# Delta stage: the second head's key products, masks and decay products in the second third of a step

**Profile.** How to read it: one execution, slowest core, us unless ns; L and a number is a source line. 1 busy time by engine, 2 the same in 40 slices (tenths; PEclk the granted TensorE clock), 3 DMA queues, 4 the chain that set the end, 5 groups by cost and what they waited for, 6 DMA issues and landing times. The chain is left out here.

```text
span 959.9 us, 16202 instructions; the slowest of 8 cores (954.3 to 959.9 us)
## 1 busy us (share of the span) xinstructions
PE 849.1 (88%) x4826; PEld 682.4 (71%) x4826; DVE 612.9 (64%) x1291; ACT 572.4 (60%) x1276; POOL 516.1 (54%) x754
## 2 busy tenths in 40 slices
PE   4975999999959999766899999999999999989668
PEld 2433777777747888534788889888888888878556
DVE  3533455555535988466888787888978788755111
ACT  2855555555426666457676868768586676744332
POOL 0012555544413866123978787786878778786000
PEclk8977999999969999987999999999999999999659
DMA  5202245111013221061100101010010110000000
GB/s 158 62 1 72 89 175 213 46 45 45 1 36 95 73 71 49 1 179 57 51 22 5 49 23 62 24 62 1 24 61 25 61 34 2 10 4 1 1 0 12
DMA packets 20133, 48.05 MB, mean 50 GB/s; under 512 B 4656, under 2 KB 7856, under 8 KB 19152
## 3 DMA queue, kind: packets, MB, share of 16 engines
q1 hardware_dynamic: 20048, 47.02, 15.4%
HBM read 46.68 MB, written 0.33 MB: 49 GB/s over the span
## 5 line engine op out<-in xcount | busy, mean ns | idle before, releaser
L2065 POOL TENSOR_TENSOR dl_kq<-dl_kq,dl_dec 128x256 f32<-128x256 f32 x112 | 81.7, 729 | 70.1 <-PE dl_k L1537 70.1
L1537 PE MATMUL dl_k<-dl_kq,dl_ks 128*128 128x128 f32 (+1 forms) x896 | 110.2, 275 | 3.0 <-POOL dl_ks L2068 2.0
L1537 PEld LDWEIGHTS dl_k<-dl_kq,dl_ks 128*128 128x128 f32 x896 | 106.2, 191 | 4.8 <-issue 2.7
L1502 PE MATMUL dl_a<-XN_part,dl_w_part 128*128 128x512 f32 (+2 forms) x384 | 84.1, 357 | 8.5 <-DVE dl_yq L1872 5.1
L793 POOL TENSOR_TENSOR att_prob<-att_prob,att_inv 128x128 f32<-128x128 f32 (+1 forms) x64 | 45.5, 719 | 66.6 <-DVE att_inv L822 66.6
L2068 POOL TENSOR_TENSOR dl_ks<-dl_ks,dl_dec 128x256 f32<-128x256 f32 x112 | 80.8, 721 | 0.0
L1779 ACT ACTIVATE dl_z<-dl_t 64x128 f32<-64x128 f32 x192 | 52.0, 271 | 36.3 <-PE dl_t L1563 32.7
L1502 PEld LDWEIGHTS dl_a<-XN_part,dl_w_part 128*128 128x128 f32 x384 | 59.5, 193 | 18.4 <-DVE dl_yq L1872 7.1
L1951 DVE TENSOR_TENSOR dl_tm<-dl_tm,dl_t 128x256 f32<-128x256 f32 x112 | 46.0, 415 | 37.5 <-PE dl_t L1572 36.4
L1155 POOL TENSOR_TENSOR moe_up_part<-moe_up,moe_up_part 128x512 fp32r<-128x512 f32 x25 | 35.5, 1422 | 57.8 <-ACT moe_up_part L1097 57.8
L1563 PEld LDWEIGHTS dl_t<-dl_tm,dl_mt 128*128 128x128 f32 x384 | 47.4, 190 | 21.0 <-issue 14.1
(11 more groups left out here) (268 smaller groups left out, 2294.2 us busy)
## 6 DMA issues: line engine op xcount, KB each, us to landing
dw_proj<-in_delta_w SPq DMA_DIRECT2D x8, 1152.0 KB, 5.7
att_w<-in_attn_w SPq DMA_DIRECT2D x16, 512.0 KB, 4.6
moe_up<-in_ff_up SPq DMA_DIRECT2D x5, 1024.0 KB, 6.9
dl_beta<-beta_rows SPq DMA_DIRECT2D x16, 256.0 KB, 3.4
moe_down<-in_ff_down SPq DMA_DIRECT2D x5, 512.0 KB, 8.0
dw_out<-in_delta_w SPq DMA_DIRECT2D x8, 256.0 KB, 5.4
moe_share<-route_rows SPq DMA_DIRECT2D x8, 256.0 KB, 3.4
moe_up<-in_ff_up SPq DMA_DIRECT2D x1, 1280.0 KB, 7.6
```

Of the source, the lines that this page charges most:

```text
L1502: mm = nc.tensor.matmul(out[:, 0:width], w_parts[w][:, b, (KC * m + c) * P:(KC * m + c + 1) * P], rhs(x, c), start=n == 0, stop=n == len(p ...
L1537: mm = nc.tensor.matmul(bank_k[b][:, c * CH:c * CH + reads * HALF], ks[p][:, at], second, start=True, stop=True)
L2065: nc.gpsimd.tensor_tensor(halves_of(keys, 1), halves_of(keys, 1), bcast(d[:, :, 0], 2, half), ALU.mult).then_inc(b_kd.sem, 1)
```

**Starting point.**

| | before |
|---|---|
| median of 3 runs | 961.91 us (959.16 to 1005.29) |
| profiled execution: its own time | 961.71 us |
| its span on the slowest core (core 1) | 959.9 us |
| TensorE matmuls busy | 849.1 us (88%) |
| VectorE busy | 612.9 us (64%) |
| ScalarE busy | 572.4 us (60%) |
| GpSimd busy | 516.1 us (54%) |
| key products (L1537), 896 of them | 110.2 us, 275 ns each |

**Task.**

```python
q = _short_conv(x @ Wq, conv_q)
k = _short_conv(x @ Wk, conv_k)
v = _short_conv(x @ Wv, conv_v)
...
q = _l2norm(q.reshape(B, T, H, Dk))
k = _l2norm(k.reshape(B, T, H, Dk))
...
def step(S, inp):
    q_t, k_t, v_t, ge_t, b_t = inp
    S = S * ge_t[..., None]
    kv = jnp.einsum('bhk,bhkv->bhv', k_t, S)
    upd = (v_t - kv) * b_t[..., None]
    S = S + jnp.einsum('bhk,bhv->bhkv', k_t, upd)
    o_t = jnp.einsum('bhk,bhkv->bhv', q_t, S) * scale
    return (S, o_t)
```

**Change tried.** In part B, the loop over the two heads (`b`) of a pair ran whole in the first third of a step (k = 0) on TensorE, VectorE and GpSimd. Now head 0 is taken in the first third and head 1 in the second. On TensorE, head 1's eight key products so stand in front of the level products of the second third; on VectorE, head 1's masks come behind part A's second third; on GpSimd, head 1's decay products come behind part A's first and second thirds.

```diff
--- before.py
+++ after.py
@@ -1513,29 +1513,28 @@
 
             def Bp(i, s, k):
                 p = i % 2
-                if k == 0 and s <= LEVELS:
-
-                    for b in range(PB):
-                        n = 2 * s + b
+                if k < PB and s <= LEVELS:
+                    b = k
+                    n = 2 * s + b
+                    if s == 0:
+                        pe.wait_ge(*a_ks.at(i, b + 1))
+                        pe.wait_ge(*a_nrm.at(i, b + 1))
+                        pe.wait_ge(*b_got.at(i - 1, 2 * LEVELS + b + 1))
+                    else:
+                        pe.wait_ge(*b_kd.at(i, n - 1))
+                        pe.wait_ge(*b_qd.at(i, n - 1))
+                        if s >= 2:
+                            pe.wait_ge(*b_ks.at(i, n - 3))
+                        pe.wait_ge(*b_got.at(i, n - 1))
+                    for c in range(OC0 if s == 0 else 0, NC_):
+                        at = slice(b * T + c * CH, b * T + (c + 1) * CH)
                         if s == 0:
-                            pe.wait_ge(*a_ks.at(i, b + 1))
-                            pe.wait_ge(*a_nrm.at(i, b + 1))
-                            pe.wait_ge(*b_got.at(i - 1, 2 * LEVELS + b + 1))
-                        else:
-                            pe.wait_ge(*b_kd.at(i, n - 1))
-                            pe.wait_ge(*b_qd.at(i, n - 1))
-                            if s >= 2:
-                                pe.wait_ge(*b_ks.at(i, n - 3))
-                            pe.wait_ge(*b_got.at(i, n - 1))
-                        for c in range(OC0 if s == 0 else 0, NC_):
-                            at = slice(b * T + c * CH, b * T + (c + 1) * CH)
-                            if s == 0:
-                                mm = nc.tensor.matmul(bank_k[b][:, c * CH:(c + 1) * CH], ks[p][:, at], kq[p][:, 1, at], start=True, stop=True)
-                                continue
-                            reads = 2 if c >= OC0 else 1
-                            second = kq[p][:, 0:reads, at].rearrange("p m (n two h) -> p m n two h", two=2, h=1 << s - 1)[:, :, :, 1, :]
-                            mm = nc.tensor.matmul(bank_k[b][:, c * CH:c * CH + reads * HALF], ks[p][:, at], second, start=True, stop=True)
-                        mm.then_inc(b_kk.sem, 1)
+                            mm = nc.tensor.matmul(bank_k[b][:, c * CH:(c + 1) * CH], ks[p][:, at], kq[p][:, 1, at], start=True, stop=True)
+                            continue
+                        reads = 2 if c >= OC0 else 1
+                        second = kq[p][:, 0:reads, at].rearrange("p m (n two h) -> p m n two h", two=2, h=1 << s - 1)[:, :, :, 1, :]
+                        mm = nc.tensor.matmul(bank_k[b][:, c * CH:c * CH + reads * HALF], ks[p][:, at], second, start=True, stop=True)
+                    mm.then_inc(b_kk.sem, 1)
                 l = s - 2
                 if k == 0 and l >= 1:
 
@@ -1908,8 +1907,8 @@
             def Bp(i, s, k):
                 p = i % 2
                 l = s - 1
-                if k == 0 and s <= LEVELS:
-                    for b in range(PB):
+                if k < PB and s <= LEVELS:
+                    for b in (k,):
                         dve.wait_ge(*b_kk.at(i, 2 * s + b + 1))
                         if s == 0:
 
```

**Estimate beforehand.** The prediction took TensorE as the bound, busy 49.38 of 52.00 us, with only its idle time to win or lose. It summed 8.4 + 2 - 7, about 3 us gained, to 958 us, range 949 to 966.

**After the run.** Change in run time: +1.3%.

| | before | after |
|---|---|---|
| median | 961.6 us | 974.6 us |
| ratio | | 1.0131 (95% interval 1.0117 to 1.0145) |
| profiled execution, span of its slowest core | 959.9 us (core 1) | 973.3 us (core 0) |
| span of the median core, median of the runs | 956.3 us | 965.8 us |
| slowest core above the median core, median of the runs | 2.6 us | 6.1 us |

The change made the kernel 13 us (1.3%) slower. The last two rows split these 13 us: the typical core grew by 9.5 us, and the slowest core stands 3.5 us further above it. They have different causes. The two rows on spans take the kernel before from the 20 executions beside the first four experiments.

The account below looks back on a forecast made before the run.

Parts of the forecast that it names:

- a gain of 10.4 us: TensorE's waits for ScalarE's copies filled, up to 8.4 us, plus 2 us for an earlier convolution of the second third.
- a loss of 7 us: TensorE waits 0.98 us longer for VectorE, counted once per pair of heads: about 7 us over eight pairs.
- The gain at ScalarE's copies: Eight moved key products fill TensorE's wait between the transposes and the level products: up to 8.4 us gained.
- both waits that would grow: TensorE's waits for the state (0.29 us) and the convolution (0.26 us), each said to last 0.98 us longer.
- VectorE's lag is the same in either order: At the state and convolution waits: the reason for counting only one delay of 0.98 us per pair of heads.
- The prediction's own way to the other side: Two full delays of 0.98 us in each of eight pairs, 15.7 us, against 8.4 us gained: about 969 us.
- The convolution's gain: On VectorE the second head's mask moves behind the second third's convolution, which TensorE awaits: 2 us gained.
- late masks and decay products don't matter: A level's masks and the decay products are used one step later, so their lateness should not show.

Follow-up runs that it names:

- the first four experiments: TensorE's steps 2, 3 put back: 967.4 us; only these moved: 969.4; these put back on all engines: 962.3; masks and decay products moved, TensorE as before: 962.6.

**Why the prediction was wrong.**

The prediction was 958 us with a range of 949 to 966 us, from a gain of 10.4 us against a loss of 7 us; the kernel took 974.6 us, 13 us more than before. The main cause of the measured outcome is that in steps 2 and 3 of each pair of heads TensorE waits for VectorE, and the eight key products of head 1, about 1 us of matmuls, were moved from in front of these waits to behind them. With only these two steps moved, the span of the median core (the median of the eight cores' spans) went from 956.3 to 965.4 us, and with all eight it is 965.8 us; with TensorE's products of these two steps alone put back it is 958.0 us.

Two terms of the sum failed: the gain, counted as 10.4 us, came to nothing, and the loss, counted as 7 us, was 9.1 us of the median core. The gain is by far the larger part of the error; the loss is what made the kernel slower.

- **The gain at ScalarE's copies was taken in full, and nothing of it was left.** The prediction took TensorE's wait for ScalarE's copies of the transposes, 8.4 us, as time that the moved products can fill. That is the step that failed by most. The wait fell by 3.0 us, to 5.4 us, and a new wait took as much back. Both heads' key products had covered the time in which VectorE prepares `dl_t` for the transposes; with one head's alone in front, the transposes wait: 5.5 us in all where it was 1.1 us. With the move made in every step but 2 and 3, so with these gains and without the main loss, the median core took 956.6 us, against 956.3 us before.
- **Why so little of that wait could be filled.** A part of it is due to ScalarE's own queue: in the kernel before the transposes ended at 600.60 us, but ScalarE's copies of them began at 602.02 us, behind a decay and a weight copy with no idle time between. At six of the 18 waits the copies began 1.15 to 1.43 us after the transposes had ended, and at none of the 18 did ScalarE stand idle just ahead of them. The timeline of ScalarE before:

```profile
600.88 0.72 ACT L1754 ACTIVATE dl_dec<-dl_soft,dl_nega 128x512 f32<-128x512 f32 x1
601.50 0.61 ACT L1660 ACTIVATE dl_w_part<-dw_proj 128x512 fp32r<-128x512 f32 x1
602.02 0.64 ACT L1766 ACTIVATE dl_ts<-dl_t 128x256 f32<-128x256 f32 x2
```

- **The loss was counted once a pair, and it comes at two waits.** The prediction named both waits that would grow, for the state (0.29 us) and for the convolution (0.26 us), each by 0.98 us, and then took one for each pair, 7 us in all (eight times 0.98 us would be 7.8 us), on the ground that VectorE's lag is the same in either order. The lag is indeed the same: VectorE needs 7.15 us for the stretch up to the state's copy, and 7.16 us before. But both waits grew. With only steps 2 and 3 moved, in each of six pairs on core 5, the wait for the state went from 0.3 to 1.2 us, and a single wait of 1.3 us for the convolution stands where two of 0.3 us stood. Between the two grown waits TensorE has no idle time in which to make up the first. So the waits grew by some 1.6 us a pair, and these two steps alone cost the median core 9.1 us. The prediction's own way to the other side had two full delays a pair, but against the full gain, and so came to only 969 us, which its range up to 966 us left out.
- **The clock was not thought of.** In the kernel with only steps 2 and 3 moved, the granted clock fell to 0.50 for about 6 us in the first pair on five of eight cores, beside a wait of 1.79 us for the convolution. These cores needed 2.5 us more for seven pairs than the other three.
- **The convolution's gain came and was lost again.** The 2 us counted for it, since a mask no longer stands in front of it, did come when the masks and decay products alone were moved: the wait for `dl_vc` fell from 5.7 to 3.9 us. But TensorE's key products then waited 3.3 us for the late masks. In the changed kernel, with the loss of step 3 in it, the waits for convolutions (`dl_vc` and `dl_yq`) went from 9.1 to 11.4 us.
- **That late masks and decay products don't matter was nearly right:** moved alone, with TensorE as before, the kernel took 962.6 us, 0.2% above before. Their lateness does show, in those 3.3 us.
- **Steps 4 to 7 gained nothing.** With them moved besides steps 2 and 3, the median core took 968.9 us, 3.5 us more. On core 5 the wait for ScalarE's copies fell from 9.0 to 5.4 us and that for `dl_t` rose from 1.7 to 5.4 us, which cancel. In the profiled runs the seven pairs of the median core took 407.9 and 409.8 us, so at most 2 of the 3.5 us lie there; where they come from stays open.
- **The slowest core was not thought of.** 3.5 of the 13 us are excess of the slowest core over the median one. The excess is larger in the three kernels in which TensorE's steps 0 and 1 are moved (4.1 to 6.2 us, against 2.2 to 3.2 us in the others), and only there do rare copies on VectorE take 3.9 or 6.1 us instead of 1.2 us, always on the slowest core of the profiled run. That such copies make all of the 3.5 us is argued, not shown: the other executions left no trace, and 3.3 us of the changed kernel's profiled excess of 7.8 us lie in front of the delta stage.

The differences of the median core, 9.1 us for steps 2 and 3, 3.5 us for steps 4 to 7 and a gain of 3.1 us for steps 0 and 1, add up to the 9.5 us by the way they are taken. A kernel that was not used for them tests them: with steps 2 and 3 put back it should come to 956.3 + 3.5 - 3.1 = 956.7 us, and it measured 956.6 us.

**What to carry to other kernels.**

Work that stands ahead of a wait on the bound engine is free as long as the wait is for an engine that is itself behind; moved behind the wait, it costs up to its full length, and at every such wait anew (here 0.9 and 0.7 us for 1 us of matmuls). Before filling a gap with work from elsewhere, look at what the work covers where it stands, and ask of the gap whether its releaser waits for this engine or is busy with its own queue. A wait that grows can also cost slower matmuls, when the clock falls beside it (2.5 us on five cores here). And a time that is the slowest of eight cores should be split into the median core and the excess, for they can have two causes: with TensorE's products of steps 2 and 3 put back, the one profiled execution took 974.8 us, as long as the changed kernel, and hid a recovery of 7.8 us on the median core behind two copies on one core.

**What the runs showed of the hardware.**

A copy on VectorE of 128x1024 f32 within the state buffer takes 0.75 us as a rule in the two kernels that moved the masks and left TensorE's steps 0 to 3 as before, and 1.1 to 1.2 us in the others. Rarely it took 3.93 or 6.09 us (the latter three times, to the same 10 ns): it started together with a GpSimd instruction and ended 0.55 us after the last of a row of GpSimd instructions without a gap. The Trainium skill, "SBUF — State Buffer", section "Who interferes with whom", says that a copy in a two-port mode and a GpSimd instruction contend for one pair of ports, and that whoever comes first has it for its whole instruction while the other is blocked. The trace agrees that the copy is blocked, but here for ten instructions of GpSimd (six for the copy of 3.93 us) and not for one. A copy that started in the same 10 ns as GpSimd's took 1.17 us in another pair of the changed kernel's core 0 (both at 689.62 us); there GpSimd's next instruction took 1.19 us, where it took 0.77 us beside each slow copy. So in that pair the copy came in behind GpSimd's first instruction, and what decides between the two stays open. The kernel before starts its copies close to a GpSimd instruction as well (627.88 and 627.86 us) and has no slow one in 64.

TensorE's granted clock fell to 0.50, its lower level of 1.2 GHz, around single longer waits. With only steps 2 and 3 moved it fell on five of eight cores in the first pair, beside the wait of 1.79 us; on core 5 TensorE had been busy 5.82 of the 7 us from 455 us, then 2.37 of 3 and 1.21 of 3 us. Between 455 and 470 us the kernel before, with waits of 1.47 and 0.72 us, kept 1.00 on all eight cores. The price depends on the place: those cores lost 2.5 us, while in the kernel with masks and decay products alone moved the clock fell on six of eight cores between 455 and 470 us (mean 0.89), and their seven pairs took 396.7 to 397.0 us, against 396.5 and 396.7 us on the other two.
